# A second product buffer, and another order of the first stage, in a local cross-attention kernel

### What does this kernel compute?

```python
# x: (1, 2048, 256); ctx: (1, 1601, 256); idx: (1, 2048), values 0..63; 16 heads of 16
q = split(rmsnorm(x, gamma_q) @ Wq.T)
kn = rmsnorm(ctx, gamma_kv)
k = split(kn @ Wk.T)
v = split(kn @ Wv.T)
mask = (jnp.abs(ctx_pos - idx[:, :, None]) <= 1)[:, None]      # three neighbouring keys
scores = jnp.einsum('bhqd,bhkd->bhqk', q, k) / math.sqrt(hd)
w = jnp.where(mask, jnp.square(jax.nn.relu(scores)), 0.0)
denom = jnp.maximum(w.sum(-1, keepdims=True), 1e-6)
out = jnp.einsum('bhqk,bhkd->bhqd', w / denom, v)
return x + out.transpose(0, 2, 1, 3).reshape(B, T, D) @ Wo.T
```

### What does the change do?

`prod` gets a second half, so that `multiply_keys(p)` waits for `sum_heads(p - 2)`. The table for far keys no longer has its own room, but lies over `onehot[:, FIRST:]`; so GpSimd's first one-hots of that part wait for the first pick. TensorE spreads the indices of the first pair ahead of the sum of the context's squares, those of the second behind the key projection, and projects q's first tile before `shift_rows` and its second tile right behind them, ahead of the first pick. Some `stay_awake` matmuls fall out. The value weights are loaded earlier, and the order of the calls is changed on every engine.

```diff
-        prod = sb("prod", [P, G])
+        prod = sb("prod", [P, 2, G])
-        far_table = sb("far_table", [P, 2, ND], F32R)
+        far_table = onehot[:, FIRST:].rearrange("p (k n) -> p k n", k=2)
 # sync
             load_x_t(2)
+            sp.dma_start(wkv[:, :, D:2 * D], wkv_t_tiles[:, :, D:2 * D]).then_inc(in_v, 16)
             load_x(0)
             sp.dma_start(index_all[:, EARLY:T], ...
-            sp.dma_start(wkv[:, :, D:2 * D], wkv_t_tiles[:, :, D:2 * D]).then_inc(in_v, 16)
 # scalar
+            act.wait_ge(beyond_ready, 1)
+            is_beyond = act.value_load(beyond[0:1, 0:1], min_val=0, max_val=1)
             act.wait_ge(rescale_ready, 1)
             round_rows(0, rescale, k_table, 0)
-            act.wait_ge(index_spread, 1)
+            act.wait_ge(index_spread, 2)
             nc.scalar.activation(second_index, spread[1], ACT.Copy).then_inc(second_index_copied, 1)
-            fill_table(table, 0, k_table, 0, (0, 2))
             act.wait_ge(first_q_ready, 1)
             nc.scalar.activation(q[:, 0, 0], ps_qy[:, 0], ACT.Copy).then_inc(first_q_copied, 1)
-            act.wait_ge(beyond_ready, 1)
-            is_beyond = act.value_load(beyond[0:1, 0:1], min_val=0, max_val=1)
+            fill_table(table, 0, k_table, 0, (0, 2))
+            act.wait_ge(q_ready, 1)
+            nc.scalar.activation(q[:, 0, 1], second_q, ACT.Copy).then_inc(q_copied, 1)
...
-            act.wait_ge(q_ready, 1)
-            nc.scalar.activation(q[:, 0, 1], second_q, ACT.Copy).then_inc(q_copied, 1)
             copy_q(1)
+            weigh(0)
+            copy_q(2)
             squares(0)
-            weigh(0)
-            squares(1)
-            copy_q(2)
...
 # vector
             invert_norm(rescale, 0)
+            dve.wait_ge(key_centred, 1)
+            dve.wait_ge(index_spread, 1)
+            nc.vector.tensor_scalar(onehot[:, 0:PAIR], spread[0], key_off_centre[:, 0:1], None,
+                                    ALU.is_equal).then_inc(onehot_ready, 1)
...
             split_rows(0, rescale, k_table, 0)
-            dve.wait_ge(key_centred, 1)
-            dve.wait_ge(index_spread, 1)
-            nc.vector.tensor_scalar(onehot[:, 0:PAIR], ...
             fill_table(table, 0, k_table, 0)
...
-                wait_for(dve, scored, p)
-                nc.vector.tensor_tensor(prod[:]...
+                wait_for(dve, scored, p - 1)
+                nc.vector.tensor_tensor(prod[:, p % 2]...
...
             sum_heads(1)
+            multiply_keys(2)
             invert_total(0)
-            multiply_keys(2)
             sum_heads(2)
+            multiply_keys(3)
             invert_total(1)
-            multiply_keys(3)
             weigh_pair(0)
+            sum_heads(3)
             invert_total(2)
-            sum_heads(3)
...
             multiply_keys(5)
+            sum_heads(5)
             invert_total(4)
-            sum_heads(5)
+            multiply_keys(6)
             weigh_pair(4)
-            multiply_keys(6)
             invert_total(5)
             sum_heads(6)
             weigh_pair(5)
             multiply_keys(7)
+            sum_heads_last(0)
             invert_total(6)
-            sum_heads_last(0)
+            sum_heads_last(1)
+            sum_weights_last(0)
             weigh_late(6, 0)
-            sum_weights_last(0)
-            sum_heads_last(1)
             invert_last(0)
             weigh_late(6, 1)
+            weigh_late(7, 0)
             sum_weights_last(1)
-            weigh_late(7, 0)
+            finish_fifth()
             invert_last(1)
-            finish_fifth()
             weigh_late(7, 1)
 # gpsimd
             pool.wait_ge(in_index, 16)
+            pool.wait_ge(first_k_picked, 1)
             nc.gpsimd.tensor_scalar(onehot[:, FIRST:EARLY], ...
...
             sum_weights(6)
             bound_total(6)
+            add_x(2)
             normalise(6)
-            add_x(2)
...
             sum_two_late(0)
             normalise_last(0)
             sum_third_late(0)
+            sum_two_late(1)
             bound_last(1)
-            sum_two_late(1)
+            sum_third_late(1)
             normalise_last(1)
-            sum_third_late(1)
 # tensor
-            def spread_index():
+            def spread_index(pair):
...
-                for n in range(FIRST // P):
+                for n in (2 * pair, 2 * pair + 1):
...
             stay_awake(WARM_UPS)
+            spread_index(0)
             sum_context(0)
...
-            stay_awake(2)
-            stay_awake(3, HALF)
+            stay_awake(2, HALF)
             project_rows(cx_g, 0, k_table)
-            spread_index()
-            pe.wait_ge(max_ready, 1)
-            stay_awake(2, P)
-            shift_rows(0, k_table, 0)
+            spread_index(1)
+            pe.wait_ge(beyond_ready, 1)
+            is_beyond = pe.value_load(beyond[0:1, 0:1], min_val=0, max_val=1)
             project_q_tile(0, 0, ps_qy[:, 0]).then_inc(first_q_ready, 1)
-            pe.wait_ge(beyond_ready, 1)
-            is_beyond = pe.value_load(beyond[0:1, 0:1], min_val=0, max_val=1)
+            shift_rows(0, k_table, 0)
+            project_q_tile(0, 1, second_q).then_inc(q_ready, 1)
...
             pick_tile(ps_k, onehot, table, 0, 0).then_inc(first_k_picked, 1)
-            project_q_tile(0, 1, second_q).then_inc(q_ready, 1)
             pick_second(onehot, table).then_inc(k_picked, 1)
...
             pick_values(0)
-            pick_keys(4)
             project_q(5)
             pick_values(1)
+            pick_keys(4)
...
             turn_late(2)
+            project_out_late(1)
             turn_late(3)
-            project_out_late(1)
             project_out_late(2)
             project_out_late(3)
```

More of the change, by code:

```diff
@@ L126, in local_attention @@
         far_cx_t = sb("far_cx_t", [P, C, ROW])
-        far_cx_g = prod[:, 0:C * ROW].rearrange("p (c v) -> p c v", c=C)
-        far_table = sb("far_table", [P, 2, ND], F32R)
+        far_cx_g = prod[:, 0, 0:C * ROW].rearrange("p (c v) -> p c v", c=C)
+        far_table = onehot[:, FIRST:].rearrange("p (k n) -> p k n", k=2)
         far_rescale = sb("far_rescale", [ROW, 1])
@@ L482, in _ @@
             weigh(1)
+            squares(1)
             copy_q(3)
@@ L486, in _ @@
             weigh(2)
+            copy_q(4)
             squares(3)
-            copy_q(4)
             squares(4)
+            copy_q(5)
             squares(5)
-            copy_q(5)
             weigh(3)
@@ L494, in _ @@
             copy_q(6)
+            squares(7)
             copy_turned(0)
-            squares(7)
             copy_q(7)
@@ L501, in _ @@
             copy_turned(2)
+            weigh(5)
             copy_y(1)
-            weigh(5)
             copy_turned(3)
@@ L574, in _ @@
             split_rows(0, rescale, k_table, 0)
-            dve.wait_ge(key_centred, 1)
-            dve.wait_ge(index_spread, 1)
-            nc.vector.tensor_scalar(onehot[:, 0:PAIR], spread[0], key_off_centre[:, 0:1], None,
-                                    ALU.is_equal).then_inc(onehot_ready, 1)
             fill_table(table, 0, k_table, 0)
@@ L650, in multiply_keys @@
                 dve.wait_ge(q_copied, p + 1)
-                wait_for(dve, scored, p)
-                nc.vector.tensor_tensor(prod[:].rearrange(by_pair, a=2, j=NEIGHBOURS),
+                wait_for(dve, scored, p - 1)
+                nc.vector.tensor_tensor(prod[:, p % 2].rearrange(by_pair, a=2, j=NEIGHBOURS),
                                         ps_k[:].rearrange(by_pair, a=2, j=NEIGHBOURS),
@@ L659, in multiply_first @@
                 at = slice(a * ND, (a + 1) * ND)
-                return nc.vector.tensor_tensor(prod[:, at].rearrange("p (j d) -> p j d", j=NEIGHBOURS),
+                return nc.vector.tensor_tensor(prod[:, 0, at].rearrange("p (j d) -> p j d", j=NEIGHBOURS),
                                                first_keys[a].rearrange("p (j d) -> p j d", j=NEIGHBOURS),
@@ L667, in sum_heads @@
                 wait_for(dve, clipped, p - 1)
-                nc.vector.tensor_reduce(score[:, p % 2], prod[:].rearrange("p (n d) -> p n d", d=HD), AX_X,
+                nc.vector.tensor_reduce(score[:, p % 2], prod[:, p % 2].rearrange("p (n d) -> p n d", d=HD), AX_X,
                                         ALU.add).then_inc(scored, 1)
@@ L675, in sum_heads_last @@
                 at = slice(a * NH // 2, (a + 1) * NH // 2)
-                nc.vector.tensor_reduce(score[:, LAST % 2, at], prod[:, a * ND:(a + 1) * ND].rearrange("p (n d) -> p n d", d=HD),
+                nc.vector.tensor_reduce(score[:, LAST % 2, at], prod[:, LAST % 2, a * ND:(a + 1) * ND].rearrange("p (n d) -> p n d", d=HD),
                                         AX_X, ALU.add).then_inc(late_scored, 1)
@@ L905, in sum_third_late @@
                 nc.gpsimd.tensor_tensor(w[:, a, 0], w[:, a, 0], w[:, a, 2], ALU.add).then_inc(late_summed, 1)
+            sum_weights(0)
             add_eps(0)
-            sum_weights(0)
             bound_total(0)
```

(43 more changed lines are left out.)

### What did one profiled run look like?

How to read it: one execution, slowest core, us unless ns; L and a number is a source line. 1 busy time by engine, 2 the same in 40 slices (tenths; PEclk the granted TensorE clock), 3 DMA queues, 4 the chain that set the end, 5 groups by cost and what they waited for, 6 DMA issues and landing times.

```text
span 60.0 us, 1029 instructions
## 1 busy us (share of the span) xinstructions
PE 54.8 (91%) x287; PEld 44.6 (74%) x287; DVE 48.8 (81%) x57; ACT 30.7 (51%) x90; POOL 42.2 (70%) x83
## 2 busy tenths in 40 slices
PE   3999999899999997999999999798997999999920
PEld 2765876868789977868888788586876987889800
DVE  3254535999999999999999999999999999882520
ACT  0856553059875999686945370743037246045000
POOL 4700147302898897898989999989998489999000
PEclk9999999999999999999999999999999999999999
DMA  0499899999999930000000000005002205015962
GB/s 0 85 330 315 185 253 351 330 321 390 373 350 350 350 111 0 0 0 0 0 0 5 0 0 11 0 0 175 0 0 89 85 0 175 0 54 192 320 227 87
DMA packets 7254, 8.27 MB, mean 138 GB/s; under 512 B 704, under 2 KB 6096, under 8 KB 7248
## 3 DMA queue, kind: packets, MB, share of 16 engines
q1 hardware_dynamic: 6784, 7.90, 40.6%
q10 hardware_dynamic: 464, 0.31, 1.7%
HBM read 6.11 MB, written 2.10 MB: 137 GB/s over the span
## 4 chain that ended last, share of the span: by engine, by line
PE 35%; DVE 33%; issue 23%; POOL 2%; DVEq 1%; ACT 1%; POOLq 0%
DVE prod L652 14%; DVE wv L711 7%; DVE score L668 7%; PE ps_qy L1074 6%; PE ps_v L1091 6%; PE ps_k L1074 4%; PE ps_t L1057 3%; PE ps_k L999 2%; PE ps_k L972 2%; PE ps_v L1057 2%; DVE inverse L698 2%; PE ps_v L983 2%; DVE prod L660 2%; PE ps_v L999 2%; PE ps_v L1074 2%
## 5 line engine op out<-in xcount | busy, mean ns | idle before, releaser
L1021 PE MATMUL ps_qy<-wq,xt 128*128 128x256 f32 x60 | 14.5, 383 | 0.4 <-ACT q L474 0.2
L1021 PEld LDWEIGHTS ps_qy<-wq,xt 128*128 128x128 f32 x60 | 11.1, 190 | 2.6 <-issue 1.2
L711 DVE TENSOR_TENSOR wv<-ps_v,weight_n 128x1536 f32<-128x1536 f32 (+1 forms) x8 | 12.3, 1540 | 0.0
L652 DVE TENSOR_TENSOR prod<-ps_k,q 128x1536 f32<-128x1536 f32 x7 | 12.2, 1739 | 0.1
L668 DVE TENSOR_REDUCE score<-prod 128x96 f32<-128x1536 f32 x7 | 12.0, 1719 | 0.2
L1074 PE MATMUL ps_qy<-wo,o_t 128*128 128x256 f32 x48 | 11.4, 381 | 0.1
L1074 PEld LDWEIGHTS ps_qy<-wo,o_t 128*128 128x128 f32 x48 | 8.9, 190 | 1.4 <-issue 0.4
L999 PE MATMUL ps_k<-table,onehot 128*128 128x512 f32 (+1 forms) x34 | 8.6, 372 | 0.5 <-DVE prod L652 0.5
L999 PE MATMUL ps_v<-table,onehot 128*128 128x512 f32 (+1 forms) x28 | 7.0, 372 | 0.3 <-DVE wv L711 0.3
L999 PEld LDWEIGHTS ps_k<-table,onehot 128*128 128x128 f32 x34 | 5.5, 189 | 2.0 <-issue 1.1
L862 POOL TENSOR_TENSOR wv<-wv 128x512 f32<-128x512 f32 x5 | 6.4, 1281 | 0.6 <-DVE wv L711 0.5
(11 more groups left out here) (89 smaller groups left out, 77.0 us busy)
## 6 DMA issues: line engine op xcount, KB each, us to landing
xs<-x SPq DMA_DIRECT2D x4, 512.0 KB, 9.5
xt<-x_t SPq DMA_DIRECT2D x3, 512.0 KB, 8.6
y<-xs SPq DMA_DIRECT2D x6, 256.0 KB, 2.2
wkv<-wkv_t SPq DMA_DIRECT2D x2, 256.0 KB, 5.9
xt<-x_t SPq DMA_DIRECT2D x2, 256.0 KB, 3.6
index_all<-index_row SPq DMA_DIRECT2D x1, 512.0 KB, 8.4
wq<-wq_t SPq DMA_DIRECT2D x1, 256.0 KB, 3.2
index_all<-index_row SPq DMA_DIRECT2D x1, 256.0 KB, 5.6
```

What stands on the lines that cost most here:

```text
L652: nc.vector.tensor_tensor(prod[:].rearrange(by_pair, a=2, j=NEIGHBOURS), ps_k[:].rearrange(by_pair, a=2, j=NEIGHBOURS), q[:, p % Q_HELD].u ...
L711: return nc.vector.tensor_tensor(wv[:, p % 2, at].rearrange("p (n d) -> p n d", d=HD), values_bank(p)[:, at].rearrange("p (n d) -> p n d", ...
L1021: last = nc.tensor.matmul(to, xt[:, c, at + a * P:at + (a + 1) * P], wq[:, c], start=c == 0, stop=c == C - 1)
```

### How fast was the old version?

| what | us |
|---|---|
| time, median of 3 (lowest to highest) | 61.80 (61.67 to 63.06) |
| the profiled execution: its own time | 61.8 |
| the profiled execution: span of the core | 60.0 |
| TensorE (PE) busy | 54.8 (91% of the span) |
| VectorE (DVE) busy | 48.8 (81%) |
| GpSimd (POOL) busy | 42.2 (70%) |
| ScalarE (ACT) busy | 30.7 (51%) |

### What was predicted before the run?

VectorE's queue, then TensorE's, was taken to bound the kernel, so only bubbles could be won. First stage +0.1 and second multiply -0.2 gave -0.1 us; with a little more possible in the head, 61.6 us was forecast, range 60.9 to 62.3.

### Faster or slower?

The edit cost 4.2% of the run time.

The changed kernel takes 65.07 us (median of 10, 64.06 to 65.25), the kernel before in the same session 62.12 us (61.51 to 63.42): ratio 1.042 with a 95% interval of 1.033 to 1.051, so slower. That ratio is formed without the executions that lie over 1.5% above the fastest of their kernel; the changed kernel's usual time is among those left out, and by the plain medians the ratio is 65.07 / 62.12 = 1.047. The profiled execution took 65.09 us, with a span of 63.3 us against 60.0.

The account below looks back on a forecast made before the run.

Parts of the forecast that it names:

- The key projection comes some 0.26 us earlier: First stage, TensorE: about 0.55 us saved on warm-ups, about 0.29 spent on the early spread, so 0.26 us earlier.
- The shift begins 0.09 us later and the first multiply about 0.1 later: First stage: q's tile of 0.86 us comes ahead of the shift, which begins at 6.95; the first multiply about 0.1 later.
- About 0.2 us is saved at the second multiply: VectorE: the second multiply no longer waits for the first reduction, and overlapping neighbours save about 0.2 us.
- The later reorderings cancel, and the turns find their inputs in time: After the first stage: one dependent pair split, another made; each late turn's input is ready about 0.3 us ahead.
- The strongest way to slower: Early flag reading stalls the head, late GpSimd sums use up 0.3 us slack: 62.6 us; slower by over 2%: 0.08.
- Two queues, VectorE's and then TensorE's, set the time: Whole kernel: VectorE bounds it until pair 5's weighing ends at 45.3 us, then TensorE to the last add.

### Why was the prediction wrong?

61.6 us was forecast (60.9 to 62.3 as the range), within 2% of before; the kernel takes 65.07 us and is 4.2% slower (interval 3.3 to 5.1%). The main cause is TensorE's clock in the first stage. In the profiled executions TensorE came up from 1.2 to 2.4 GHz at about 5.2 us before the change and at about 13.6 us after it, so all of TensorE's work from the key projection to the first multiply ran at the lower rate: a q tile of four matmuls took 1.71 us at best instead of 0.86. The profiled span grew by 3.3 us. With the five warm-ups ahead of the key projection and both spreads behind it put back as they were, and all else of the change kept, the kernel took 62.47 us, 0.996 (0.990 to 1.002) of the time before.

What TensorE did before its rate rose: in both kernels it went from 1.0 us on without a gap, first with eleven matmuls of ones (2.53 us). Behind them, the kernel before had the sum of squares, 0.70 us of warm-ups and the key projection. The changed one had 0.61 us of a spread with 16 input rows, the sum of squares and 0.22 us of warm-ups. Each of the two edits keeps the rate low past 11 us in its profiled execution when made alone in the kernel before: the warm-ups cut gave 64.81 us, the spread moved ahead gave 64.54 us, the kernel before beside them 62.44 us (three executions of four took 64.6 and 64.4 us or more, the fourth 63.38 and 63.04 us). With the warm-ups cut, TensorE stood idle for 0.48 us in their place, for the key weights hadn't landed. The Trainium skill, page "TensorE: Matmul & The Clock Gate", section "Part 1: The HAM clock gate", says that TensorE's clock passes either half or all of its pulses depending on how busy TensorE has been, and that from one run to the next the same kernel may have more or fewer slow matmuls. The traces agree on both: the spacing of 0.43 against 0.215 us is a factor of two, and in the kernel with the early work put back the key projection, begun at the same 4.74 us behind the same instructions, took 1.74 us where it took 1.31 in the profile before. What exactly in the moved spread or in the cut warm-ups matters wasn't told apart.

Point by point:

- **The key projection comes some 0.26 us earlier**, from warm-ups saved and half a spread added: failed. It began at 5.10 us, 0.17 later. The spread took 0.61 us, where half of the old four (0.29) was set down for it; that half had been read at the higher clock and back to back. The warm-ups shrank by 0.48 us (0.70 to 0.22), not 0.55. And the saved warm-ups had little to give: with the warm-ups alone cut, TensorE waited 0.48 us for the key weights' DMA and began at 4.92 us, where it was 4.93 before.
- **The shift begins 0.09 us later and the first multiply about 0.1 later**: this is the step that broke the forecast, its term of +0.1 us for the first stage. It took the durations of the kernel before over, as though the clock were a given, while the change removes warm-ups and moves work ahead of them. The first multiply came 3.46 us later (9.69 and 13.15 us) and the first reduction 3.38. By the prediction's own terms the first pick was due at about 8.85 us (8.76 before), and it began at 12.47. The difference of 3.6 us is made up of the late start (0.43), the key projection (1.76 for 1.13), the second spread (0.62 for 0.29), q's first tile (2.01 for 0.86), the shift (1.28 for 1.04) and q's second tile (1.71 for 0.88): 0.43 + 0.63 + 0.33 + 1.15 + 0.24 + 0.83 = 3.61 us. The prediction also missed a small gain of 0.33 us between the first pick and the first reduction (2.94 us before, 2.61 after). Before, the chain ran there through q's second tile and ScalarE's copy of it, which now stand ahead of or beside the pick; how much of the gain is due to that isn't shown.
- **About 0.2 us is saved at the second multiply**: held. From the first reduction's start to the second multiply's start it was 1.88 us before and 1.67 after, and 1.67 too with the early work put back. The reason given for it was only half right: the second pair's keys were to be ready over a microsecond earlier, but they were ready 1.19 us into the first reduction, 1.63 before, which was early enough.
- **The later reorderings cancel, and the turns find their inputs in time**: nearly held. From the second multiply to the end of pair 5's weighing 0.18 us were gained (31.75 to 31.57), and behind that weighing 0.31 us were lost (14.67 to 14.98): TensorE was still turning pair 4 when the weighing ended at 48.32 us, and came to the picks of pair 6 at 48.60. With the first stage of before, the rest of the change together gave a ratio of 1.001 (0.996 to 1.006).
- **The strongest way to slower** was looked for in the early reading of the branch flag and in late sums on GpSimd. It gave 62.6 us and named the wrong cause: with the flag read early and q's tile ahead of the shift, and TensorE's early work as before, nothing was lost.
- **Two queues, VectorE's and then TensorE's, set the time**: right in the main, and the reason why nothing of the loss was won back, for VectorE works without a pause from 15.08 to 48.32 us and can't make up for a later start. But up to 28.4 us the changed kernel's chain of waits runs through TensorE, where before it had gone over to VectorE from 10.63 us on.

### What carries over to other kernels?

A matmul on unused data ahead of the first stage is not idle filler: before one is cut, or other work is moved among them, ask at which rate all that follows will run, and price the lower one. Here 0.5 us of warm-ups and one moved spread together decided some 3 us, and either alone over 2 us by the medians. Read the rate from the duration and spacing of one fixed shape of matmul along the trace, since the granted clock can show full speed throughout. A margin like this should be tried over several executions, for a single one may come out on either side.

### What did the runs show of the hardware?

- TensorE at its lower level shows in no clock column here. The stretches of the changed kernel (from, to, length; busy time of PE, PEld, DVE, ACT, POOL; granted clock; DMA share; GB/s):

```profile
7.00:8.00 1.00, 1.00 (x4) 0.79 (x4) 0.47 (x1) 0.82 (x2) 0.00 (x0) 1.00 0.71 239
...
14.00:16.00 2.00, 2.00 (x12) 1.72 (x10) 1.90 (x3) 0.40 (x1) 0.84 (x1) 1.00 1.06 383
```

  Both stretches read as fully busy with a granted clock of 1.00, and the first has 4 matmuls to the us, the second 6. Their mixes differ, so it is the spacing of equal matmuls (0.43 and 0.215 us) that tells the level.
- TensorE can be busy without a gap for over 12 us and still be at the lower level: from 1.0 to 13.6 us in the changed kernel.
- More dense work doesn't always raise the rate sooner: with 13 matmuls of ones at the start in place of 11, ahead of the moved spread, it rose past 12 us all the same, and the kernel took 65.45 us.
- In the eight profiled executions the rate rose either between 5.2 and 6.5 us (the kernel before, the one with the early work put back, the one with the whole old first stage) or between 11.5 and 13.6 us (the other five), never between. The three first took 61.8 to 62.9 us, the other five 64.4 us or more.
- Whether the rate rises early seems to vary between executions of one program; this is read from times alone, since each kernel has one trace. The changed kernel with its warm-ups back took 62.65 us once and 65.1 to 65.5 three times; with the warm-ups alone cut, the kernel before took 63.38 us once and 64.6 to 65.3 three times.
